# Second attention: the retrieved row and the bias enter the scores through a table of keys and products over 32 partitions

## What was changed

The score of a token and a key is split in three: the centred x (own part), r, and the bias. With the rotary turn written out, the parts of r and of the bias are products over 16 entries each of a token table (sin and cos of its position, and for the bias these times std) with a table of keys (`key_rows`: the keys times Wq r, and times the bias). 1/std is taken out of the scores and put into the exponential's scale. The own scores and masks of units 0 to 2 are made inside the last top-k; the score banks stay open until `row_scores` adds its part over 32 partitions.

```diff
+IDLE = dict(..., row=4, scores=3)
+        turned = att(4 * P + 3 * 2 * SK)
+        key_part = turned[:, 0:2 * HALF].rearrange("p (g n) -> p g n", g=2)
+        token_part = turned[:, 2 * HALF:2 * HALF + S].rearrange("p (t n) -> p t n", t=NT)
...  SyncE
+            sp.wait_ge(ct_ps, NT)
+            sp.dma_start(spare[:, 0:NT * HD + 4 * HD], turn_d).then_inc(turn_in, 16)
...
-            sp.wait_ge(q_turned, 4)
+            sp.wait_ge(q_turned, 2)
+            sp.wait_ge(kT_done, 4)
+            sp.wait_ge(based, 3)
             sp.dma_start(ew[10][:, 2 * PART:], ew_d[10][:, 2 * PART:]).then_inc(ew_in[10], 16)
...  GpSimd
-            inv_std(2)
+            for t in range(NT):
+                pool.wait_ge(mv_done, 2 * NT + t + 1)
+                pool.tensor_tensor(std[:, t:t + 1], mv[:, t, 1:2], phalf[:, t:t + 1], ALU.pow).then_inc(std_done, 1)
+                pool.tensor_tensor(rstd[:, t:t + 1], mv[:, t, 1:2], mhalf[:, t:t + 1], ALU.pow).then_inc(rstd_done, 1)
             pool.wait_ge(x_done, 2 * NT)
-            pool.wait_ge(q_turned, 4)
+            pool.wait_ge(sub_done, 5)
             add_bias(1)
...  ScalarE
+            scale = -0.25 if layer == 0 else rstd[:, t:t + 1]
+            act.wait_ge(turn_in, 16)
+            act.activation(token_rows[:, :, :, 0:HD], waves..., ACT.Copy).then_inc(based, 1)
+            # and four copies that write the bias part of picks, all before the row is there
             act.wait_ge(op_ps, 1)
             act.activation(r_row, ps[:, AGG_BANK, 0:D], ACT.Identity, scale=tg[:, 2:3], accum_out=r_sum
                            ).then_inc(op_copied, 1)
-            copy_x(2, SUM_BANK, (0,))
-            copy_turned_r(0)
-            diagonal(0)
-            copy_x(2, SUM_BANK, (1,))
-            diagonal(1)
-            copy_turned_r(1)
+            def scaled_by_std(t):
+                act.wait_ge(std_done, t + 1)
+                act.activation(token_rows[:, t, :, HD:TURN], waves[:, t].unsqueeze(1).to_broadcast([P, 4, HD]), ACT.Copy,
+                               scale=std[:, t:t + 1]).then_inc(scaled_rows, 1)
+            # copy_token_part(t): PSUM to token_part[:, t]; copy_key_part(g): PSUM to key_part[:, g]
+            scaled_by_std(0)
+            copy_key_part(0)
+            copy_token_part(0)
+            scaled_by_std(1)
+            copy_token_part(1)
+            copy_key_part(1)
             attend(1)
...  TensorE
+            def own_scores(u):
+                g, t = unit(u)
+                pe.wait_ge(q_turned, g + 1)
+                pe.wait_ge(kbr_done, 2 + g + 1)
+                for a in range(2):
+                    rows = slice(ROWS * a, ROWS * a + ROWS)
+                    mm(ps[:, 2 * u + a, 0:HALF], q_sb[rows, g, P * t:P * t + P],
+                       kbr[rows, g].rearrange("p h k -> p (h k)"), False, False)
+            def masked(u):     # two bf16 matmuls of the mask, as scores() had them, now first in the bank
+            def key_rows(g):
+                pe.wait_ge(picked, g + 1)
+                for a in range(2):
+                    ins = mm(key_rows_of(g)[:, a], picks[:, g].rearrange("p b j -> p (b j)"),
+                             kbr[:, g, 2 * a:2 * a + 2].rearrange("p h k -> p (h k)"), False)
+                ins.then_inc(kr_ps, 1)
+            def turn_tokens(t):
+                pe.wait_ge(scaled_rows, t + 1)
+                mm(ps[:, FT_BANK[t], SPARE:SPARE + P], token_rows[:, t].rearrange("p b j -> p (b j)"), ident, False
+                   ).then_inc(ft_ps, 1)
+            def row_scores(u):
+                g, t = unit(u)
+                pe.wait_ge(ft_done, t + 1)
+                pe.wait_ge(kr_done, g + 1)
+                for a in range(2):
+                    rows = slice(TURN * (2 * t + a), TURN * (2 * t + a) + TURN)
+                    ins = mm(ps[:, 2 * u + a, 0:HALF], token_part[rows, t], key_part[rows, g], False, True)
                 ins.then_inc(s_ps, 1)
...  attend(1), where scores(1, 0..2), turn_weights(1, 0), scores(1, 3) stood
+                    row_scores(0)
+                    key_rows(1)
+                    row_scores(1)
+                    pe.wait_ge(x_done, 2 * NT)
+                    masked(3)
+                    row_scores(2)
+                    own_scores(3)
+                    keep_clock(IDLE["scores"], 7, SPARE, False)
+                    turn_weights(layer, 0)
+                    row_scores(3)
...
-            for t in range(NT):
-                mm(ps[:, SUM_BANK[t], 0:D], ident, x_sb[:, t], True, False)
-            top_k(2, 16)
+            top_k(2, 16, {1: lambda: masked(0), 2: lambda: own_scores(0), 3: lambda: masked(1), 4: lambda: own_scores(1),
+                          5: lambda: masked(2), 6: lambda: own_scores(2)}, {2: 1, 4: 1, 6: 1}, AGG_BANK)
             # rounds 1, 3, 5: 4 fillers behind the mask; rounds 2, 4, 6: 1 filler; rounds 0, 7: 7 as before
...
             ins.then_inc(op_ps, 1)
+            keep_clock(IDLE["row"], COUNT_BANK)
...
-            for t in range(NT):
-                mm(ps[:, SUM_BANK[t], 0:D], sel4.to_broadcast([P, P]), r_row, False, True).then_inc(r_ps, 1)
+            mm(ps[:, R_BANK, 0:D], sel4.to_broadcast([P, P]), r_row).then_inc(r_ps, 1)
             pe.wait_ge(r_col_done, 1)
-            for g in range(2):
-                row_products(g)
-            for t in range(NT):
-                spread_over_features(t)
-            pe.wait_ge(mask_done, 1)
+            row_products(0)
+            row_products(1)
+            key_rows(0)
+            turn_tokens(0)
+            turn_tokens(1)
             attend(1)
...  VectorE
-            rotate_bias()
...
-            for t in range(NT):
-                dve.wait_ge(r_ps, t + 1)
-                stats(2, t, ps[:, SUM_BANK[t], 0:D])
+            dve.wait_ge(r_ps, 1)
+            for t in range(NT):
+                dve.tensor_tensor(x_sb[:, t], ps[:, R_BANK, 0:D], x_sb[:, t], ALU.add).then_inc(x_done, 1)
+                dve.wait_ge(x_done, NT + t + 1)
+                stats(2, t, x_sb[:, t])
+                if t == 0:
+                    pick_rows(0)
+            pick_rows(1)
...  VectorE, attend(1): add_row, scale_query gone
-                    add_row(0)
-                    scale_query(0)
-                    scale_query(1)
-                    add_row(1)
-                    shift_scores(1, 0)
-                    scale_query(2)
-                    scale_query(3)
-                    shift_scores(1, 1)
-                    shift_scores(1, 2)
-                    shift_scores(1, 3)
+                    for u in range(4):
+                        shift_scores(1, u)
+            def pick_rows(g):  # signs times Wq r, 128x64 elements, into picks
+                dve.wait_ge(wr_ps, g + 1)
+                dve.wait_ge(based, 2 + g)
```

More of the change, by code:

```diff
@@ L42 @@
 PR_DVE = 4
-IDLE = dict(start=21, keys=2, tile=4, norm1=9, norm2=19, norm3=14, search=5, step=7, busy=5, wide=4, small=7, last=5, row=4)
+IDLE = dict(start=21, keys=2, tile=4, norm1=9, norm2=19, norm3=14, search=5, step=7, busy=5, wide=4, small=7, last=5, row=4, scores=3)
 MASKED = -float(2.0 ** 100)
@@ L69, with flamingo_kernel @@
 WCOLS = 2 * DC * F + FC * D
+TURN = 2 * HD
+SPARE, RCOL_AT, WR_AT = 320, 500, 504
 WG, WU, WD = 0, DC * F, 2 * DC * F
-def flamingo_kernel(nc, x_d, keys_d, mask_d, const_ds, attn0_ds, attn1_d, few_d, pat_d, piw_d, pv_d, oiw_d, op_d,
+def flamingo_kernel(nc, x_d, keys_d, mask_d, const_ds, attn0_ds, attn1_d, few_d, turn_d, pat_d, piw_d, pv_d, oiw_d, op_d,
                     gate_d, ew_d, sw_d, out_d):
@@ L169, in flamingo_kernel @@
         q_sb = att(2 * S).rearrange("p (g t) -> p g t", g=2)
-        qa, qb = (att(2 * P).rearrange("p (b t) -> p b t", b=2) for _ in range(2))
-        kT, kraw, kswap = (att(2 * SK).rearrange("p (g k) -> p g k", g=2) for _ in range(3))
+        turned = att(4 * P + 3 * 2 * SK)
+        qa, qb = turned[:, 0:2 * P], turned[:, 2 * P:4 * P]
+        kT, kraw, kswap = (turned[:, at:at + 2 * SK].rearrange("p (g k) -> p g k", g=2)
+                           for at in (4 * P, 4 * P + 2 * SK, 4 * P + 4 * SK))
+        key_part = turned[:, 0:2 * HALF].rearrange("p (g n) -> p g n", g=2)
+        token_part = turned[:, 2 * HALF:2 * HALF + S].rearrange("p (t n) -> p t n", t=NT)
         v_sb = att(D)
@@ L174, in flamingo_kernel @@
         few = att(3 * FEW_DIGITS * FEW_RADIX)
-        r_sum, minus_mean, r_col, turned_r = att(1), att(1), att(DC), att(4)
-        q_bias = prob[:, 1, 0:2 * S].rearrange("p (g t) -> p g t", g=2)
-        spread_rstd = xn
+        r_sum, minus_mean, r_col, std, phalf = att(1), att(1), att(DC), att(NT), att(NT)
+        spare = xn_eo[:, 0:NT * D]
+        waves, signs = spare[:, 0:NT * HD].rearrange("p (t j) -> p t j", t=NT), spare[:, NT * HD:NT * HD + 4 * HD]
+        token_rows = spare[:, 128:128 + NT * P].rearrange("p (t b j) -> p t b j", t=NT, b=4)
+        picks = prob[:, 1, 0:2 * P].rearrange("p (g b j) -> p g b j", g=2, b=4)
```

(148 more changed lines are left out.)

20 lines of the change are left out of this document (12 added, 8 removed).

## The program it belongs to

```python
x = x + tanh(g_ffn[0]) * L0_ffn(layernorm(x))         # L0_ffn: one row r for all tokens, after three top-k
# L1_xattn on layernorm(x):
Q = proj(q, Wq, bq); K = proj(k, Wk, bk); V = proj(v, Wv, bv)      # 16 heads of 16
out = stack([x1 * sin - x2 * cos, -x1 * cos - x2 * sin])           # _rope, over pairs of features
scores = einsum('bhqd,bhkd->bhqk', _rope(Q), _rope(K))
p = softmax(where(mask, -max, scores)); p = where(mask, 0, p)
x = x + tanh(g_xattn[1]) * ((p @ V) @ Wo.T + bo)
```

## Baseline

| | us |
|---|---|
| median of 3 runs | 168.73 (167.2 to 168.85) |
| the profiled execution, its own time | 167.93 |
| its span on the slowest core (core 4) | 165.9 |
| spans of the eight cores | 161.8 to 165.9 |
| PE busy on core 4 | 153.6 (93%) |
| DVE, ACT, POOL busy on core 4 | 82.7, 49.0, 24.0 |

### Profiler output for the unedited kernel

How to read it: one execution, slowest core, us unless ns; L and a number is a source line. 1 busy time by engine, 2 the same in 40 slices (tenths; PEclk the granted TensorE clock), 3 DMA queues, 4 the chain that set the end, 5 groups by cost and what they waited for, 6 DMA issues and landing times.

```text
span 165.9 us, 3134 instructions; the slowest of 8 cores (161.8 to 165.9 us)
## 1 busy us (share of the span) xinstructions
PE 153.6 (93%) x1252; PEld 107.3 (65%) x1253; DVE 82.7 (50%) x284; ACT 49.0 (30%) x120; POOL 24.0 (14%) x41
## 2 busy tenths in 40 slices
PE   7799999999989999899778889999998999999992
PEld 5576897988855656774555683699887653343641
DVE  1419834800488797855785157943568231120212
ACT  3126763344610003304000132762383122211110
POOL 4236002200000000024000020400523700000000
PEclk9999999999999999999999955799999999999999
DMA  5899999999989999999999999998599617916001
GB/s 114 239 312 316 317 348 338 330 340 334 336 308 321 352 300 348 333 338 353 353 332 338 341 333 340 358 338 312 164 293 381 226 28 208 408 21 240 0 4 63
DMA packets 7678, 45.85 MB, mean 276 GB/s; under 512 B 1008, under 2 KB 3056, under 8 KB 4848
## 3 DMA queue, kind: packets, MB, share of 16 engines
q1 hardware_dynamic: 7376, 45.18, 81.4%
q10 hardware_dynamic: 288, 0.47, 1.5%
HBM read 45.39 MB, written 0.26 MB: 275 GB/s over the span
## 4 chain that ended last, share of the span: by engine, by line
PE 76%; DVE 15%; DMA 3%; issue 3%; ACT 1%; SPq 0%; DVEq 0%
PE ps L607 69%; DMA keep<-in_const 3%; PE ps L718 3%; DVE att L1238 3%; DVE keep L1252 2%; DVE keep L1255 2%; PE ps L619 1%; PE ps L1007 1%; DVE keep L1366 1%; DVE att L1244 1%; DVE keep L1365 1%; DVE att L1235 1%; DVE keep L1403 1%; PE ps L743 1%; PE ps L976 1%
## 5 line engine op out<-in xcount | busy, mean ns | idle before, releaser
L607 PE MATMUL ps<-keep 128*128 128x256 bf16 (+7 forms) x242 | 38.5, 295 | 2.1 <-POOL keep L356 0.9
L607 PEld LDWEIGHTS ps<-keep 128*128 128x128 bf16 (+2 forms) x242 | 24.8, 116 | 11.2 <-issue 3.7
L607 PE MATMUL ps<-att 128*128 128x34 f32 (+6 forms) x132 | 22.2, 364 | 0.6 <-DVE att L1189 0.6
L607 PEld LDWEIGHTS ps<-att 128*128 128x128 f32 (+3 forms) x132 | 15.8, 205 | 3.8 <-issue 2.5
L607 PE MATMUL ps<-keep,first 128*128 128x256 f32 (+1 forms) x80 | 16.3, 363 | 0.0
L607 PEld LDWEIGHTS ps<-keep,first 128*128 128x128 f32 x80 | 14.1, 195 | 1.6
L607 PE MATMUL ps<-att,keep 128*128 128x64 bf16 (+6 forms) x144 | 11.2, 218 | 3.8 <-DVE att L1238 3.3
L607 PEld LDWEIGHTS ps<-att,keep 128*128 128x128 bf16 (+4 forms) x144 | 7.9, 113 | 9.6 <-DVE att L1238 8.0
L371 POOL TENSOR_TENSOR keep<-keep 128x1 f32<-128x1 f32 x8 | 4.5, 570 | 41.4 <-DVE keep L1055 41.4
L1394 DVE COPY keep<-ps 128x256 f32<-128x256 f32 x4 | 1.7, 425 | 16.4 <-PE ps L607 16.4
L514 ACT ACTIVATE ps<-ps 128x256 f32<-128x256 f32 x16 | 5.9, 372 | 7.8 <-PE ps L607 7.8
(11 more groups left out here) (201 smaller groups left out, 261.6 us busy)
## 6 DMA issues: line engine op xcount, KB each, us to landing
big<-in_piw SPq DMA_DIRECT2D x4, 2048.0 KB, 33.8
big<-in_ew SPq DMA_DIRECT2D x5, 1536.0 KB, 28.6
att<-in_ew SPq DMA_DIRECT2D x3, 1536.0 KB, 11.8
first<-in_ew SPq DMA_DIRECT2D x2, 1536.0 KB, 25.6
ffn<-in_ew SPq DMA_DIRECT2D x2, 1536.0 KB, 21.4
first<-in_ew SPq DMA_DIRECT2D x6, 512.0 KB, 5.7
second<-in_attn SPq DMA_DIRECT2D x1, 2052.0 KB, 21.2
first<-in_pat SPq DMA_DIRECT2D x1, 2048.0 KB, 15.4
```

Source lines behind the costliest of these rows:

```text
L607: return pe.matmul(out, lhsT, rhs, start=start, stop=stop, skip_group_check=True)
```

## Forecast, written ahead of the run

Bound by a serial chain from the retrieved row through ScalarE, TensorE, VectorE and TensorE to scores; full-clock gains sum to -1.0 us, half clock adds 1 to 2, perhaps offset by denser work: 167.9 us, range 165.3 to 170.3.

## Timing with the edit

Change in run time: +4.8%.

| | before | after |
|---|---|---|
| median, us | 168.14 (167.09 to 168.85, 5 runs) | 175.73 (175.02 to 193.62, 5 runs) |
| ratio | | 1.048, 95% interval 1.041 to 1.055 |
| the profiled execution, its own time | 167.93 | 175.07 |
| span of its slowest core | 165.9 (core 4) | 173.2 (core 5) |
| spans of its eight cores | 161.8 to 165.9 | 164.5 to 173.2 |

The kernel became 4.8% slower, where 167.9 us, no change, had been forecast.

A forecast was written before the change was run, and what follows sets the result against it.

The forecast's parts named there:

- That the fall comes again: Second attention, after the row's copy: TensorE drops to half clock as before, since the one-column products preceding the fall stay.
- That half clock costs 1 to 2 us more: Between first score pair and first transpose: TensorE must fit about 6 us where 3.3 were needed, +1 to +2 us.
- denser work may shorten the stretch by as much: Behind the row's sum: filler and denser work after it may shorten the clock's fall by as much as +1 to +2 us.
- The strongest way to end slower: Second attention: the fall comes as before and lasts through all the new products, giving 170.5 us.
- Own score products fit into the last top-k's rounds: Last top-k: its rounds have room for three units' own scores, 0.79 us a pair, in place of filler matmuls.
- identity products gone save up to 0.4 us: Ahead of the last top-k: the identity products go, saving up to 0.4 us.
- From the row's copy to the first maximum 6.8 to 6.9 us in place of 6.96, at full clock: Serial chain through the second standard deviation, scaling and score product: a gain of about 0.1 us.
- Sum at full clock -1.0 us: Whole kernel at full clock: chain about 0.1 us, work behind it about 0.5, identity products up to 0.4.
- 165.5 us if the clock does not fall: Whole kernel: the time forecast if TensorE's fall to half clock does not come.

## Looking back

### Why the prediction was wrong

The cause of the 7.6 us (168.14 to 175.73 us) is the TensorE clock in the second attention, and behind it the number of partitions that the new products use. The clock falls to 1.2 GHz a few us after the retrieved row is copied, as it did before; then it stayed there for 11.8 to 27.6 us per core in place of 0.6 to 10.3, and on four of the eight cores (27.3 to 27.6 us) the unchanged transposes and value products behind were made at half speed too. These cores took 172.3 to 173.2 us, the other four 164.5 to 168.1, and the slowest core counts. With the new products over 64 partitions instead of 32, at the same duration, the kernel took 168.43 us and the half clock lasted 6.7 to 10.2 us. With the score products of the old kernel cut to 32 partitions and nothing else changed, that kernel took 176.8 us. With 21 fillers ahead of the new products, so that the clock hardly fell, it took 166.83 us. With three 64-partition pairs put back between the 32-partition ones it took 179.18 us, and with all of these on 64 partitions 170.38 us.

Point by point:

- **That the fall comes again, because the one-column products of Wq with the row stay**: right, on all eight cores.
- **That half clock costs 1 to 2 us more, since TensorE must fit about 6 us of products between the first score pair and the first transpose, and that denser work may shorten the stretch by as much**: this is the step that failed, though its price was right: from the first score pair to the first transpose TensorE took 7.7 us at half clock (core 5 after, 97.10 to 104.83) in place of 5.7 (core 4 before, 99.67 to 105.40), 2.0 us more. (Behind the first pair it was 6.3 in place of 4.3, where about 6 and 3.3 were given.) What failed is that the fall would end there or sooner. The step took density as busy time. TensorE was indeed busy without a pause, 4.00 of 4.00 us in stretch after stretch, and on four cores the clock did not come back: the work was of few partitions. The stretch grew from at most 10.3 to over 27 us, to the end of the attention, and from the row's copy to the last output product the slowest core took 33.2 us in place of 23.9. The strongest way to end slower was put at 170.5 us because it let the fall last only through the new products.
- **Own score products fit into the last top-k's rounds; identity products gone save up to 0.4 us**: right. On core 5 after, this top-k and the products behind it, from the copy ahead of them to the row's copy, took 15.98 us; on core 4 before 16.41. The other cores agree: 15.98 to 16.00 against 16.39 to 16.41.
- **From the row's copy to the first maximum 6.8 to 6.9 us in place of 6.96, at full clock**: it was 7.37 us with the 21 fillers in; how much of that is theirs was not measured, so this step is open. At half clock it took 8.13 us (core 5 after, 90.42 to 98.55) where 9.34 had been needed (core 4 before, 92.46 to 101.80): between these two cores the shorter chain brought 1.2 us. Over all cores with the fall it was 7.8 to 8.8 us against 7.4 to 9.3.
- **A term that was missing**: 1/std enters the exponentials as a scale from memory. Eight of 77 columns took 2.56 us where they took 1.84, 0.09 us each, and the larger ones 0.81 where they took 0.72. With the clock kept, the first eight stand on the chain that ended last, between the first maximum and the first transpose, and the larger ones do not. The Trainium skill's page "ScalarE: Activation LUTs" (What ACT_TABLE_LOAD costs) gives about 93 ns for each per-partition operand of an activation; an estimate by that figure is 0.74 us for eight, and the trace agrees with 0.72.
- **Sum at full clock -1.0 us, and 165.5 us if the clock does not fall**: not shown. With the fall filled the kernel took 166.83 us against 168.07 of before, a ratio of 0.994 (0.989 to 1.000). That is -1.2 us, but the kernel before loses time to its clock in the 168.07. Cores whose mean clock was 0.996 or more took 160.7 to 162.0 us in the kernel before (7 cases, median 161.2) and 160.8 to 165.6 with the change and the fillers (61 cases, median 161.8). So no gain at full clock was measured; what the fillers themselves cost in this was not.

What stays open: whether it is the partitions as such, or something that goes with them (such as the number of cells of the array at work), that the clock follows; all products compared used 128 columns of the array. Open too is why, with the 32-partition products and the same work at the same times, one core got its clock back at 107 us and another only at 122. Filler on 128 partitions between the 32-partition products shortened the stretch to 6.9 to 21.8 us, less than expected, at 175.0 us, and other executions of it took 173.8, 182.3 and 182.6 us: that a mix can restore the clock was seen in part only.

### What to carry to other kernels

Splitting a product into narrow pieces (fewer partitions, the same columns) does not make it cheaper where the columns set the duration, and it can cost the clock of all that follows. Before moving wide work ahead of a point where the clock falls, look at what is left behind that point: its number of partitions, not only its busy time. If the fall is known, filler just ahead of it, in the sparse part, is worth far more (8.9 us here, with 21 fillers) than filler in the work after it (about 1.3 us, with 18).

### What the runs showed of the hardware

- A pair of f32 products with 308 columns took 1.40 us at half clock on 32 and on 64 partitions alike, but the clock's return followed the partitions: half clock for 6.7 to 10.2 us on 64, 11.8 to 27.6 us on 32, in otherwise equal kernels. On 32 it was half of the cores that had the long stretch; with 64, none of the eight cores stood at half clock for more than 13.8 us in any of ten executions.
- TensorE can be busy for 12 us without a pause and stay at 1.2 GHz throughout, when 32- and 64-partition f32 products take turns; the same order with 64 throughout was at full clock within 11.6 us of the fall.
- Transposes of 128x128 and value products on 105 partitions run on at full clock if they begin at it (1.23 us for ten). Where the value products began at half clock (2.24 us for ten), it stayed at half through all four units, on each of the 15 cores where this was seen: four of the kernel after, three with the own products put back, all eight of the old kernel on 32 partitions.
